# Decoder layer on one core: attention in parts of 8, 4 and 4 tiles, recurrence pairs placed inside it

## The edit

The attention takes the 16 tiles in parts: all eight groups over tiles 0 to 7 (64 steps), then all groups over tiles 8 to 11, then over tiles 12 to 15 (32 steps each). In the first part the split weights are stored to device memory (`w_split`); in the other two they are loaded from there, eight transfers a group, instead of being split again. During the second half of the attention the recurrence of finished tiles is cut into slots, one per attention step, eleven slots from one pair to the next (`PITCH`); each operation lies one slot behind its producer. The slots that are left run two per step in the first 20 of the 32 shared steps; the routing is at step 20. The reciprocal becomes Ln and Exp on ScalarE with one correction; the four subtractions for `dE` become one on GpSimd, with the bias added on ScalarE. The transposed queries and the output projection share one PSUM bank, and a step's matmuls for the values come ahead of those for the probabilities. The shared steps take tiles 0 to 11 for both halves, then 12 to 15. Weight pieces are twice as wide. Cut to its core:

```diff
+HB = B // 2
-PIECE = WCOLS // B
+PIECE = WCOLS // HB
+    w_split = nc.dram_tensor("w_split", (NG, 2, P, WCOLS), F32, kind="Internal").ap()
+    xn_rows = nc.dram_tensor("xn_rows", (10, P, DW), F32, kind="Internal").ap()
...
+        SPLIT = NSTEP_B // 2
+        PITCH = 11
+        NLATE = 5
...
+        def place_of(s):
+            if s < SPLIT:
+                return (s // HB) % 2, s % HB, (s // HB) % NG
+            i = s - SPLIT
+            return (i // 4) % 2, HB + 4 * (i // 32) + i % 4, (i // 4) % NG
...
+        def rec_pe(pe, w, at):
+            p, r = w // PITCH, w % PITCH
+            q, k = p, p - 1
+            front, back, far = p < NQ, 0 <= k < NQ, 0 <= k - 1 < NQ
+            if at == "end" and r == 1 and front:
+                pe.wait_ge(ln_done, 2 * call_front(q) + 1)
...
+                transposes(pe, R_, lambda c: lnf(0)[:, c, :], trK)
...
+            if at == "end" and r == 2 and far:
...
+                                             gate_hl[:, w_, c, :], start=n == 0, stop=n == 11)
...
+            if at == "mid" and r == 3 and back:
+                pe.wait_ge(y_done, k + 1)
...
+                transposes(pe, R_, lambda c: y_of(c, 0), trY)
...
+        def rec_act(act, w, at):
...
+            if r == 4:
+                if at == "first":
+                    act.wait_ge(d2_done, q + 1)
+                for c in (0, 1) if at == "first" else (2, 3):
+                    seg_c = a2[:, 2 * c:2 * c + 2, 1:T + 1]
+                    act.activation(seg_c, seg_c, ACT.Exp, bias=wcol[:, c:c + 1]).then_inc(a2_done, 1)
...
+            if at == "second" and r == 9:
+                act.wait_ge(den_done, q + 1)
+                act.wait_ge(e2v_done, q + 1)
+                act.activation(e2[:, :, 1:T + 1], qS[:, :, 0:T], ACT.Ln).then_inc(ln_den, 1)
+            if at == "first" and r == 10:
+                act.wait_ge(ln_den, q + 1)
+                act.activation(e2[:, :, 1:T + 1], e2[:, :, 1:T + 1], ACT.Exp, scale=-1.0).then_inc(inv_done, 1)
...
+        def rec_dve(dve, w):
...
+            if r == 0 and back:
+                dve.wait_ge(inv_done, k + 1)
+                dve.tensor_tensor(qS[:, :, 0:T], qS[:, :, 0:T], e2[:, :, 1:T + 1], ALU.mult).then_inc(rec_done, 1)
...
+            if r == 5 and front:
+                dve.wait_ge(a2_done, KC * q + KC)
+                dve.wait_ge(e2_done, q + 1)
+                dve.tensor_tensor_scan(flat(qS), flat(a2), flat(e2), 0.0, ALU.mult, ALU.add).then_inc(qscan, 1)
...
+            if r == 5 and back:
+                dve.wait_ge(res_done, 2 * k + 2)
+                ln_stats(dve, call_back(k), 2 * k, 1, used=2 * call_back(k - 1) + 2 if k else 0)
...
+        def wants(s):
+            fixed = isinstance(s, int)
...
+            rec = fixed and SPLIT - 1 <= s < NSTEP_B
+            return front, mid, back, tail, rec
...
+        def shared_of(t):
+            if t < 2 * NAB:
+                return t // NAB, t % NAB
+            return (t - 2 * NAB) // (B - NAB), NAB + t % (B - NAB)
+
+        def rec_slots(t):
+            return [SPLIT + 2 * t, SPLIT + 2 * t + 1] if t < ROUTE_AT else [None] * 2
...
+                        for h in range(2):
+                            sp.dma_start(w_split[bass.ds(g, 1), h, :, at].rearrange("o p c -> (o p) c"),
+                                         w_hl[h][:, fw, at].bitcast(F32)).then_inc(split_st, 16)
...
+                def sp_group(i):
+                    r = i % 4
+                    n = i // 4 + 1
+                    for c in {0: (), 1: (0, 1), 2: (2,), 3: (3,)}[r]:
+                        at = slice(c * D * 2, (c + 1) * D * 2)
+                        if c == 3:
+                            sp.wait_ge(wo_done, SPLIT + 4 * (n - 1))
+                        for h in range(2):
+                            sp.dma_start(w_hl[h][:, n % 2, at].bitcast(F32), w_split[n % NG, h, :, at])\
+                                .then_inc(group_in[n % 2], 16)
...
+                def step(s, par, fw, b, g):
...
+                    if back:
+                        dve.wait_ge(oT_hi, s - 1)
+                        dve.tensor_tensor(oT[:, 1, :, :], heads(OT_[:, 0:256]), oT[:, 0, :, :].bitcast(F32),
+                                          ALU.subtract).then_inc(oT_lo, 1)
+                    if rec:
+                        rec_dve(dve, s - SPLIT)
+                    if mid:
+                        dve.wait_ge(p_hi, s)
+                        dve.tensor_tensor(pT[:, 1, :, :], heads(ex), pT[:, 0, :, :].bitcast(F32),
+                                          ALU.subtract).then_inc(p_lo, 1)
...
+                def shared_step(t, par, front, back):
+                    slots = rec_slots(t) if front else [None] * 2
+                    hook(slots[0])
...
+                    if front:
+                        dve.wait_ge(tg_done, t + 1)
+                        gated(dve, GATE[par])
+                    hook(slots[1])
...
+                    if t == ROUTE_AT:
+                        routing(dve)
+                    if t == COUNT_AT:
                         places(dve)
```

## What the kernel has to compute

```python
# x, ctx: (16, 128, 512) float32; 16 heads of 128; 16 experts, 6 per token, 352 wide
def attn(x):                      # q, k, v = x @ w.T; rmsnorm and rope on q and k
    s = 50 * tanh(q @ k.T * 128 ** -0.5 / 50)
    return softmax(causal(s)) @ v @ wo.T

def wkv(w, u, k, v):              # 128 steps of the recurrence, per batch row and channel
    no = max(o, u + kt); A = exp(o - no); E = exp(u + kt - no)
    y = (A * p + E * vt) / (A * q + E)
    no2 = max(w + o, kt); A2 = exp(w + o - no2); E2 = exp(kt - no2)
    p, q, o = A2 * p + E2 * vt, A2 * q + E2, no2

def ffn(x):                       # shared expert, 704 wide, plus the six chosen experts
    return sum(combine[e] * silu_mul(x @ w1[e].T) @ w2[e].T) + shared(x)

x = x + attn(layernorm(x))
x = x + wkv(w, u, layernorm(x), ctx)
x = x + ffn(layernorm(x))
```

## Where the time went without the edit

| | |
|---|---|
| median of three runs | 2295.32 us |
| profiled execution | 2296.02 us, span 2294.2 us |
| TensorE, busy | 2057.3 us (90%) |
| VectorE, busy | 1191.3 us (52%) |
| ScalarE, busy | 898.0 us (39%) |
| GpSimd, busy | 1001.1 us (44%) |
| DMA | 351.46 MB, mean 153 GB/s |
| mean granted TensorE clock | 0.946 |

### Its profile

The page is one execution under the profiler, slowest core; times in us unless marked ns, Lnnn a source line. Parts: engine busy times, 40 slices in busy tenths (PEclk is TensorE's granted clock), DMA queues, the critical chain, the costliest instruction groups (busy, mean ns, idle before and its releaser), DMA issues. The chain is left out here.

```text
span 2294.2 us, 43901 instructions
## 1 busy us (share of the span) xinstructions
PE 2057.3 (90%) x12188; PEld 1844.2 (80%) x12189; DVE 1191.3 (52%) x2390; ACT 898.0 (39%) x2127; POOL 1001.1 (44%) x1130
## 2 busy tenths in 40 slices
PE   3999999999999999991457586999999999999998
PEld 2888888888888888881456476989999999988887
DVE  5555555555555555558999956433333333333322
ACT  4545455454545454443242411223333333333322
POOL 3333333333333333334554516256732432288874
PEclk9999999999999999995667688999999999999999
DMA  8544444444444444430122226555643443388897
GB/s 309 181 150 165 155 158 158 155 164 149 167 148 165 152 162 156 158 114 9 57 95 63 89 83 221 180 192 195 217 132 118 137 137 118 117 198 203 191 202 207
DMA packets 182578, 351.46 MB, mean 153 GB/s; under 512 B 19456, under 2 KB 72960, under 8 KB 182528
## 3 DMA queue, kind: packets, MB, share of 16 engines
q1 hardware_dynamic: 129056, 240.60, 31.7%
q0 software_dynamic: 21504, 51.13, 9.5%
q10 hardware_dynamic: 31968, 59.12, 8.1%
HBM read 206.60 MB, written 144.18 MB: 153 GB/s over the span
## 5 line engine op out<-in xcount | busy, mean ns | idle before, releaser
L1216 PE MATMUL bank<-w_hi,xT 128*128 x1776 | 477.0, 331 | 14.1 <-issue 11.8
L411 PE MATMUL bank<-w_hi,xT 128*128 128x512 f32 x1024 | 350.0, 403 | 6.3 <-DMA xT<-xT_att 6.3
L1216 PEld LDWEIGHTS bank<-w_hi,xT 128*128 128x128 f32 x1776 | 316.6, 189 | 35.5 <-issue 32.4
L675 DVE TENSOR_TENSOR hT<-bank,hT 128x384 fp32r<-128x384 f32 x143 | 79.5, 556 | 425.8 <-ACT hT L672 425.8
L584 POOL TENSOR_TENSOR rr<-rr,expo 128x4 f32<-128x4 f32 x128 | 128.9, 1007 | 392.5 <-DVE rr L524 392.5
L1216 PE MATMUL bank<-w_lo,xT 128*128 x888 | 287.2, 323 | 0.0
L411 PEld LDWEIGHTS bank<-w_hi,xT 128*128 128x128 f32 x1024 | 193.9, 189 | 47.3 <-issue 6.7
L1226 PE MATMUL bank<-w_hi,hT 128*128 x666 | 227.7, 396 | 2.4 <-DVE hT L675 2.1
L453 PE MATMUL bank<-w_hi,xT 128*128 128x256 f32 x1024 | 209.3, 287 | 0.0
L411 PE MATMUL bank<-w_lo,xT 128*128 128x512 f32 x512 | 202.6, 396 | 0.0
L672 ACT ACTIVATE hT<-bank 128x384 fp32r<-128x384 f32 x143 | 70.2, 491 | 326.1 <-PE bank L665 325.7
(11 more groups left out here) (217 smaller groups left out, 4665.9 us busy)
## 6 DMA issues: line engine op xcount, KB each, us to landing
xT<-xT_att SPq DMA_DIRECT2D x128, 512.0 KB, 3.5
xg<-aA SPq DMA_DIRECT2D x128, 264.0 KB, 3.5
yg<-aA SPq DMA_DIRECT2D x128, 256.0 KB, 3.7
raw<-in_weights SPq DMA_DIRECT2D x176, 136.0 KB, 3.5
xT<-xT_ffn SPq DMA_DIRECT2D x32, 512.0 KB, 3.9
qS<-xg ACTq DMA_DIRECT2D x56, 264.0 KB, 3.0
pS<-xg ACTq DMA_DIRECT2D x55, 264.0 KB, 3.0
yg<-a ACTq DMA_DIRECT2D x56, 256.0 KB, 2.3
```

Of the source, the lines that this page charges most:

```text
L411: last = pe.matmul(bank[par][:, :], xT[:, par, a, c * P:(c + 1) * P], w_hl[w][:, fw, c * 512:(c + 1) * 512], start=n == 0, stop=n == 11)
L675: dve.tensor_tensor(hT[:, 1, :], src[:, 0:IP], hT[:, 0, :].bitcast(F32), ALU.subtract).then_inc(hT_lo, 1)
L1216: last = pe.matmul(out_[:, 0:I], xT[:, par, a, c * P:(c + 1) * P], flat(w_hl[w])[:, bass.ds(at + (c * 2 * I + half_ * I), I)], start=n == ...
```

## Timing with the edit

The kernel now needs 4.4% less time.

The changed kernel takes 2196.07 us (median of eight runs, 2188.43 to 2206.34) against 2296.04 us for the kernel before, also of eight: the ratio is 0.9559, 95% interval 0.9537 to 0.9581, so about 100 us less. The profiled execution took 2192.49 us, its span 2190.7 us.

A forecast was written before the change was run, and what follows sets the result against it. TensorE was taken to bound the attention, VectorE the recurrence stretch. From 557 us to the expert blocks 533, 162, 101 and 6 make 802 instead of 953 us, 151 less: 2145 us, between 2095 and 2215.

The forecast's parts named there:

- the overlap: Recurrence stretch, 1058 to 1366 us, VectorE busy 275 of 308 us: put under the TensorE-bound attention; 151 us go in all.
- The rival: Follow-up's theory 2: the lighter recurrence is the gain, most of the 100 us stays, 2230 us or less; no chance given.
- An attention step with its slot takes 8.6 us: Attention's second half: 7.6 us a step, 0.55 of added TensorE work, 0.4 of waits; 62 slots, 533 us.
- The attention is over at about 1090 us: End of the attention: 62 slots of 8.6 us, 533 us, counted from 557 us on.
- Some 6 us for the joint: Between 557 us and the first expert block: one term of some 6 us for the joint.
- 18 shared steps with two slots each: Shared steps carrying two recurrence slots: 9 us each by the chain through VectorE, GpSimd and ScalarE, 162 us.
- 14 plain steps with the routing: Shared steps without recurrence slots, routing included: 7.2 us each (144 us over 20), 101 us.
- The expert blocks stay at 784 us: Expert blocks at the kernel's end: unchanged at 784 us.
- The slower ending that was named: Queued recurrence operations hold TensorE in every slot, dropping its clock: 11 us a slot, about 2,380 us; chance of slower 0.04.

## Review

### Why the prediction was right in its cause and 51 us short

The forecast was 2145 us, between 2095 and 2215, and the kernel took 2196 us. The main cause is the overlap: the recurrence runs under attention steps that TensorE sets. Shown by undoing that alone: with the same 65 slots (the pieces into which the recurrence is cut, one per attention step) run behind the attention instead of inside it the kernel took 2328 us, 132 us more and slower than the kernel before. There an attention step took 7.59 us instead of 8.62 (65 us less over 63 steps), and the slots standing alone took 199 us. The rival, that the lighter recurrence gives the gain without the overlap, fell with this run for the recurrence cut as it is now; the lighter operations in the kernel before were not run. With the reciprocal put back on VectorE the changed kernel lost 23 us and was still 3.4% faster than before. The Trainium skill says in "Perfetto Trace Analysis", section "Optimization Strategy", that regimes with different busiest engines may gain from being interleaved; this case's stages agree, 308 us with VectorE busy for 275 before, none such after.

Step by step:

- *An attention step with its slot takes 8.6 us: 7.6 as before, 0.55 of TensorE's added work and 0.4 of waits.* Right in size: 543.1 us over 63 steps is 8.62; TensorE was busy 524.15 of 551.7 us, so 8.19 busy (0.6 above 7.6) and 0.43 idle a slot. Where the waits come from was only in part foreseen, so that the 0.4 came out owes something to luck. The prediction looked to VectorE, with 6.3 us of work a slot and a longest slot with a scan and the statistics. VectorE worked 5.8 us a slot (370.99 over 64), and of TensorE's 27.5 us of waits 8.8 lie around that scan. Another 15.8 lie in two other slots of the eleven, where VectorE itself sat idle 1.7 and 2.4 us for ScalarE: behind the causal mask's product on GpSimd, which took 1.3 to 1.6 us in place of 0.74, and in one of the two behind Ln with its table load. With 22 of a pair's 24 gate matmuls left out a step with its slot took 8.40, with the denominator computed on half of the columns 8.44. Not foreseen was the clock: after 24 gate matmuls in 2.96 us the next matmuls begin at the half clock (the changed kernel's TensorE; the first of an attention step's matmuls a slot earlier, at 1029.81, and the same one behind the gate matmuls, at 1040.65):

```profile
1029.81 0.47 PE L1046 MATMUL bank<-w_hi,xT 128*128 128x512 f32 x1
...
1037.84 2.96 PE L478 MATMUL bank<-gate_hl,stage 128*128 128x16 f32 x24
1040.65 0.77 PE L1046 MATMUL bank<-w_hi,xT 128*128 128x512 f32 x1
1041.22 0.63 PE L1046 MATMUL bank<-w_lo,xT 128*128 128x512 f32 x1
```

- *The attention is over at about 1090 us.* It was over at 1095.9. The first 64 steps took 10.3 us more than before, 6.3 of them in two steps from 286 us on (11.5 and 10.0 us instead of 7.6). TensorE waited 3.7 us there for nothing that the trace names, at the first turn back of the loop; that cause stays open.

- *Some 6 us for the joint.* Missed, the first of two terms that were too small. There are two joints, and one term for both: the other, from the last shared step to the expert blocks, is counted with the plain steps below. Behind the last full attention step, three more steps carry the last tile through, and TensorE has only a chain over all engines to follow: 22.0 us at a granted clock of 0.63 before the first shared matmul. The waits in it:

```profile
1096.10 0.63 PE L178 MATMUL bank<-ident,rot 128*128 128x128 f32 x4 [0.49 <-DVE xres L1480]
1099.46 1.52 PE L1076 MATMUL bank<-vE,pT 128*128 128x130 f32 x6 [2.73 <-issue]
1109.66 1.52 PE L1076 MATMUL bank<-vE,pT 128*128 128x130 f32 x6 [4.42 <-issue]
1115.25 0.77 PE L1094 MATMUL bank<-w_hi,oT 128*128 128x512 f32 x1 [0.98 <-DVE oT L1483]
```

With the recurrence run behind the attention instead of inside it this running out still took 19.7 us, so nearly all of it is the attention's own and not the recurrence's.

- *18 shared steps with two slots each take 9 us by the chain through VectorE, GpSimd and ScalarE, 162 us.* The sum came out (160.0 us, 1117.9 to 1277.9) by luck, as the reason did not: the first five steps took 58 us, the other thirteen 102, 7.8 each, and from 1180 on TensorE was busy 94.25 of 98 us, so that it set these steps and not the chain. Of the first five, TensorE waited 10.9 us for tiles and 5.7 for VectorE and ScalarE. The tiles: 4.6 us for the third step, and 6.2 us, between the fifth and the sixth, for a tile whose 512 KB were sent behind a transfer of 2640 KB that takes 9.6 us (TensorE, changed kernel):

```profile
1139.78 0.66 PE L730 MATMUL bank<-w_hi,xT 128*128 128x352 f32 x1 [4.64 <-DMA xT<-xT_ffn]
1176.13 0.66 PE L730 MATMUL bank<-w_hi,xT 128*128 128x352 f32 x1 [6.21 <-DMA xT<-xT_ffn]
```

- *14 plain steps with the routing take 7.2 us each, 101 us.* Missed, the second term: 125.7 us to the first expert block, joint included. The price was 144 us over 20 steps of the kernel before, but most steps there took 6.3 us and the rest was mainly two stalls while VectorE made the tables; spread over 20 and taken 14 times, a part of them was lost, and the routing itself, which VectorE worked out ahead of that stretch before (1355.9 to 1363.0 us), was left out. In the changed kernel, too, a plain step takes 6.3 us; the three steps with stalls took 12.4, 14.1 and 17.6 us, 25 us more together, the first of the fourteen 3.3 us more, as the last pair's gate matmuls still ran in it, and the last one with the joint 13.6 us. The stalls of the kernel before:

```profile
1386.49 0.77 PE L658 MATMUL bank<-w_hi,hT 128*128 128x512 f32 x1 [6.49 <-DVE hT L675]
...
1424.95 0.76 PE L658 MATMUL bank<-w_hi,hT 128*128 128x512 f32 x1 [10.04 <-DVE hT L675]
```

and of the changed one, the routing's first:

```profile
1306.82 1.19 PE L1145 MATMUL bank<-aA,e 128*128 128x256 f32 x2 [3.43 <-issue]
1323.75 0.77 PE L740 MATMUL bank<-w_hi,hT 128*128 128x512 f32 x1 [6.09 <-issue]
1347.64 0.77 PE L740 MATMUL bank<-w_hi,hT 128*128 128x512 f32 x1 [9.64 <-issue]
```

- *The expert blocks stay at 784 us.* About right: they took 787.1.

Together: 6 for the late end of the attention, 22 for the running out, 2 less in the carrying steps, 19 behind them (125.7 against 101 and the 6 set for the joint), 3 in the blocks: 48 us, and 2145 + 48 is 2193, about the profiled time. That the running out and the tables are what was missing is read from the traces; no run took either away.

The slower ending that was named, 11 us a slot and 14 us a shared step that carries two slots, needed the queued recurrence operations to hold TensorE in every slot. They hold it only where a burst exceeds the slot's room: with the 6.5 us reciprocal put back in VectorE's queue one slot in eleven went from 7.6 to 14.3 us.

### What to carry to other kernels

A stage bound by one engine can be hidden in another stage's slack if its operations are cut to fit and queued a step behind their producers; price it per slot as the bounding engine's own added instructions plus the bursts that exceed the room. Look at the longest burst on every engine of the chain, not at the mean load, and when a wait names an engine, see whether that engine was itself waiting. Price fixed stalls (a pipeline running out, a serial table) as single sums, never as a mean per step, since they stay whole when the number of steps changes.

### What the runs showed of the hardware that was not expected

VectorE's operations of one size, 128x1024, took 1.22, 2.13 or 2.45 us in the mean (groups on VectorE, in the 199 us of the kernel that runs the recurrence behind the attention). The long ones ran beside GpSimd products: L635 took 2.35 us four times, each time beside two of them, and 1.22 us once without; L672 took 2.3 us four times and 3.0 once, each time beside one. L668 took 1.22 us although it overlapped one, but it had begun 0.1 to 0.2 us ahead of it.

```profile
L672 DVE TENSOR_TENSOR qS<-qS,dE 128x1024 f32<-128x1024 f32 x5 | 12.2, 2447 | 0.1
L635 DVE TENSOR_TENSOR qS<-qS,e 128x1024 f32<-128x1024 f32 x5 | 10.6, 2126 | 0.9 <-ACT e L575 0.9
...
L668 DVE TENSOR_TENSOR qS<-qS,aA 128x1024 f32<-128x1024 f32 x5 | 6.1, 1220 | 17.8 <-ACT aA L565 17.8
```

The product with the causal mask on GpSimd, a median of 736 ns before, went up to 2744 ns inside the changed attention. The line of the mask, before (minimum, median, maximum in ns):

```profile
L592 POOL TENSOR_TENSOR pS<-pS,mask x128: 727/736/747, 66.9 to 1028.8; 128x256 f32<-128x256 f32 x128
```

and after:

```profile
L1353 POOL TENSOR_TENSOR ex<-ex,mask x128: 717/742/2744, 66.0 to 1106.4; 128x256 f32<-128x256 f32 x128
```

Of the 128 masks 38 took over 0.8 us, and all of them ran beside a scan or a product of the recurrence on VectorE; the other 90 took at most 0.75 us, and none of them did. Beside the product of 1.22 us the mask took 1.39 us; with that product cut to half of its columns (0.68 us) it took 0.86, and both times it ended 0.6 us after the product. The two share no tile.

The Trainium skill, "SBUF — State Buffer", section "SBUF: two separate sides", calls the port pair of VectorE and GpSimd an exclusive lock held for a whole instruction, also by a VectorE operation with two inputs in SBUF against a GpSimd operation that reads SBUF. This case's trace agrees, in that the mask grew and shrank with VectorE's operation; no run here separated the port from other causes.

The gate matmuls, 24 in 2.96 us without a gap but only 16 columns wide, are followed by matmuls at the half clock (0.77 us in place of 0.47), as a wait of 4.17 us is. With 2 of the 24 left the next matmul took 0.48 us.
